# Placing the ninth tap's transposition directly behind the sixteen others of a chunk, in a deformable-convolution kernel

**Profiler page.** How to read it: one execution, slowest core, us unless ns; L and a number is a source line. 1 busy time by engine, 2 the same in 40 slices (tenths; PEclk the granted TensorE clock), 3 DMA queues, 4 the chain that set the end, 5 groups by cost and what they waited for, 6 DMA issues and landing times.

```text
span 273.2 us, 5575 instructions
## 1 busy us (share of the span) xinstructions
PE 241.6 (88%) x1944; PEld 209.2 (77%) x1944; DVE 214.5 (79%) x472; ACT 172.3 (63%) x364; POOL 168.4 (62%) x218
## 2 busy tenths in 40 slices
PE   2599998999989999998998999989999999999800
PEld 2487667799988789987998898989987776777600
DVE  5689555989897999559987779986488797699493
ACT  2478765979777978877789877857316406640140
POOL 8210499999767868786686996574910600937051
PEclk9999998899999999999999999999999999999965
DMA  7924777543443322333322333310000000000016
GB/s 216 374 68 150 222 258 240 164 151 124 135 140 126 126 96 75 108 117 108 106 98 86 107 124 126 104 45 0 2 0 0 2 1 0 0 0 2 5 50 262
DMA packets 25593, 28.13 MB, mean 103 GB/s; under 512 B 2509, under 2 KB 23613, under 8 KB 25560
## 3 DMA queue, kind: packets, MB, share of 16 engines
q1 hardware_dynamic: 24912, 25.95, 28.9%
q10 hardware_dynamic: 648, 1.76, 1.8%
HBM read 19.87 MB, written 6.78 MB: 98 GB/s over the span
## 4 chain that ended last, share of the span: by engine, by line
PE 59%; DVE 21%; ACT 9%; issue 4%; DMA 3%; POOL 1%; SPq 1%; POOLq 0%; DVEq 0%
PE PS L940 13%; PE PS L847 6%; PE PS L800 5%; PE PS L849 5%; PE PS L848 5%; PE PS L829 4%; DVE slo L1548 4%; PE PS L975 4%; PE PS L831 4%; PE PS L830 4%; DVE vlo L1559 3%; ACT vhi L1156 3%; PE PS L729 3%; DVE st L1447 2%; ACT shi L1144 2%
## 5 line engine op out<-in xcount | busy, mean ns | idle before, releaser
L583 POOL TENSOR_TENSOR vt<-rowm,hat 128x1026 f32<-128x1026 f32 x36 | 70.8, 1967 | 26.7 <-PE PS L809 25.2
L1559 DVE TENSOR_TENSOR vlo<-PS,vhi 128x576 fp32r<-128x576 f32 (+2 forms) x88 | 50.0, 588 | 18.1 <-ACT vhi L1156 17.8
L1156 ACT ACTIVATE vhi<-PS 128x576 fp32r<-128x576 f32 (+2 forms) x88 | 43.8, 523 | 19.6 <-PE PS L831 19.4
L1548 DVE TENSOR_TENSOR slo<-PS,shi 114x512 fp32r<-114x512 f32 (+1 forms) x68 | 43.2, 673 | 6.4 <-ACT shi L1144 6.1
L847 PE MATMUL PS<-vhi,wdhi 128*128 128x256 f32 x144 | 43.5, 302 | 1.1 <-ACT xb L1163 1.1
L829 PE MATMUL PS<-shi,patch 114*128 114x288 f32 (+1 forms) x136 | 43.2, 318 | 0.5 <-DVE omr L1822 0.3
L830 PE MATMUL PS<-slo,patch 114*128 114x288 f32 (+1 forms) x136 | 40.8, 300 | 0.0
L831 PE MATMUL PS<-shi,patch 114*128 114x288 f32 (+1 forms) x136 | 40.6, 298 | 0.0
L848 PE MATMUL PS<-vlo,wdhi 128*128 128x256 f32 x144 | 40.5, 281 | 0.0
L849 PE MATMUL PS<-vhi,wdlo 128*128 128x256 f32 x144 | 40.5, 281 | 0.0
L1144 ACT ACTIVATE shi<-PS 114x512 fp32r<-114x512 f32 (+1 forms) x68 | 36.7, 592 | 4.3 <-PE PS L800 3.7
(11 more groups left out here) (214 smaller groups left out, 513.1 us busy)
## 6 DMA issues: line engine op xcount, KB each, us to landing
patch<-xt SPq DMA_DIRECT2D x136, 114.0 KB
xt<-xtv SPq DMA_DIRECT2D x4, 1024.0 KB, 6.3
xs<-in_x SPq DMA_DIRECT2D x3, 512.0 KB, 7.9
wraw<-in_L_conv_w SPq DMA_DIRECT2D x2, 576.0 KB, 9.8
out<-xb SPq DMA_DIRECT2D x4, 256.0 KB, 2.6
wd_raw<-in_L_conv_weight ACTq DMA_DIRECT2D x1, 576.0 KB, 7.1
xs<-in_x SPq DMA_DIRECT2D x2, 256.0 KB, 4.0
omr<-omr SPq DMA_DIRECT2D x8, 64.0 KB, 4.4
```

Of the source, the lines that this page charges most:

```text
L583: g.tensor_tensor(vt[:, n % 2, :, :].rearrange("p t (r j) -> p t r j", r=WR), rowm[:, n % 2, :, :].unsqueeze(3).to_broadcast([P, TAPS, WR, ...
L1156: last = a.activation(places(vhi), src, ACT.Copy)
L1548: d.tensor_tensor(lo, src, hi, ALU.subtract).then_inc(slo_ok, 1 if pairs(n) == 2 else 3)
L1559: last = d.tensor_tensor(places(vlo), src, places(vhi), ALU.subtract)
```

**Old kernel.**

| | before |
|---|---|
| median of 3 runs | 274.92 us (273.96 to 276.36) |
| profiled execution | 274.98 us, span 273.2 us |
| PE busy | 241.6 us (88%) |
| DVE busy | 214.5 us (79%) |
| ACT busy | 172.3 us (63%) |
| POOL busy | 168.4 us (62%) |
| mean granted TensorE clock | 0.972 |
| chain that ended last | PE 59%, DVE 21%, ACT 9%, issue 4%, DMA 3% |

**Reference program.**

```python
om = conv3x3(xn, w_off) + b_off            # 27 channels: 9 dy, 9 dx, 9 masks
off_y, off_x, m = split(om, 3)
py = base_y + ky + off_y;  px = base_x + kx + off_x
sampled = bilinear(xn, py, px) * sigmoid(m)   # four corners per tap
out = einsum('bckhw,ock->bohw', sampled, weight) + bias   # 9 taps
out = groupnorm(out, groups=16) * gamma + beta
x = x + out
```

```python
out1 = relu(batchnorm(conv3x3(xn, ternary(w1))))
out2 = batchnorm(conv3x3(out1, ternary(w2)))
x = x + relu(out1 + out2)
```

**Modification.** In a slot whose `beside(n)` used nothing in bank 2, `turn_last_out(n + 2)` is now issued directly after `turn_pairs_out(n + 2)` and ahead of the second `combine` of the slot, where it stood behind it. In the other slots the order stays. No instruction is added or taken away.

```diff
                 if n and n + 2 < CHUNKS:
                     turn_pairs_out(n + 2)
+                    if not used:
+                        turn_last_out(n + 2)
                 if piece_at(n, 1):
                     combine(*piece_at(n, 1))
-                if n and n + 2 < CHUNKS:
-                    if used:
-                        pe.wait_ge(*used)
+                if n and n + 2 < CHUNKS and used:
+                    pe.wait_ge(*used)
                     turn_last_out(n + 2)
```

**Effect.** New time over old: 0.996, so close to no change.

| | before | after |
|---|---|---|
| median of 20 runs | 274.91 us (273.81 to 276.58) | 274.05 us (273.08 to 275.84) |
| ratio to before | 1 | 0.996 (95% interval 0.9945 to 0.9975) |
| profiled execution | 274.98 us, span 273.2 us | 273.3 us, span 271.5 us |
| PE busy | 241.6 us | 239.9 us |
| DVE busy | 214.5 us | 214.0 us |

The kernel is 0.86 us faster by the medians, 0.3%. The ratio, which is not exactly the quotient of the two medians, is 0.996, and its interval, 0.7 to 1.5 us faster, does not contain 1. The change is within 1%, as forecast, and about three times the 0.3 us that the sum gave, which lies outside the interval.

The account below looks back on a forecast made before the run. PE (TensorE) was taken to bound the kernel, busy 38.01 of 40 us in the loop's window; ten moved slots times 0.03 us give 0.3 us, so 274.9 - 0.3 = 274.6 us, range 273.6 to 275.7 us.

Parts of the forecast that it names:

- That TensorE bounds the loop and gains little: Loop window 60 to 100 us: PE busy 38.01 of 40 us; ten moved slots give 0.3 us, at most 1.0 us.
- That a moved turn saves a switch between transpositions and products: Ninth turn on PE: costs about 0.10 us alone, estimated 0.07 us behind the sixteen, so 0.03 us saved per slot.
- That ten slots would each keep this: Slots 2, 3, 4, 5, 7, 11, 25, 26, 27, 32: 0.03 us each, 0.3 us together.
- That GpSimd's gain has nearly nowhere to go: POOL's earlier `vt` leaves weights lying ready longer, since PE waited for `vt` only once, 0.3 us.
- The size of GpSimd's gain: POOL's waits on the ninth turn end some 0.7 to 0.9 us earlier per moved slot, up to 9 us in all.
- The strongest way to the other side: Earlier `vt` multiplications slow VectorE's copies; `slo` or `vlo` late, 0.3 us in ten slots: 277.9 us; slower over 1%: 0.04.

**Why the prediction was right in direction and too small in size.**

The forecast was 274.6 us, 0.3 us faster and within 1%; the medians of 20 runs each gave 274.91 us before and 274.05 us after, 0.86 us faster, ratio 0.996 (0.9945 to 0.9975). The main cause of that is not in the sum: 0.53 us come from one slot of the loop. In the loop, slot n samples chunk n and transposes ("turns") the weights `vt` of chunk n + 2 for nine taps, and the change issues the ninth turn earlier in the slots 2, 3, 4, 5, 7, 11, 25, 26, 27 and 32. In slot 7 the earlier ninth turn let GpSimd start and finish its multiplication of the next `vt` before VectorE reached a negation of two elements per partition, which the multiplication had been holding up and on which TensorE waits: the slot fell from 4.16 to 3.63 us. That the 0.3 us and the 0.86 us both lie within 1% does not bear out the sum; the range, 1.3 us down and 0.8 us up from the time before, was wide enough for a cause that the sum left out.

**That TensorE bounds the loop and gains little** held. 22 of the 31 slots from 2 to 32 kept their length within 0.02 us, and these slots together went from 132.17 to 131.35 us.

**That a moved turn saves a switch between transpositions and products** held, with a term somewhat too small. It was put at 0.03 us a slot, from 0.10 us for a ninth turn between products and an estimated 0.07 us behind the sixteen. Slots 3, 4 and 5 became 0.04, 0.06 and 0.06 us shorter (3.95 to 3.91, 4.31 to 4.25, 3.95 to 3.89), and one whose only change was this, slot 32, 0.06 us. By the traces a ninth turn between products costs TensorE about 0.11 us, and one directly behind the sixteen 0.06 us: the next product starts 0.68 instead of 0.60 us after the first turn, less 0.02 us at the step behind it.

**That ten slots would each keep this** did not hold. Slot 6 came out 0.13 us longer (4.29 to 4.42) after slots 2 to 5 had gained 0.23 us: VectorE did not come earlier with TensorE. A reduction of 1.34 us ended 0.62 us behind the slot's first turn before and 0.75 us after, and the `vlo` that the next sampling needs stands behind it. Slots 25 and 27 kept nothing, since TensorE then waits for VectorE at their end (0.57 instead of 0.50 us in slot 27). Slot 11 kept nothing either: the sampling behind its turns started 1.72 us after the first of them in both traces, so the moved turn only left a longer wait there, for which the trace names no engine. Slot 26 gained more, 0.16 us: its combine had waited 0.39 us for ScalarE to empty the bank, and the ninth turn now stands in that wait, where it costs nothing. With all turns but that of slot 7 moved the loop was 0.31 us shorter, close to the 0.3 us forecast, but by luck: it is made of other terms than ten times 0.03 us.

**That GpSimd's gain has nearly nowhere to go** is the step that failed. The sum looked only at whether TensorE waits for `vt`, and found 0.3 us. But when the multiplication runs also matters to VectorE. In slot 7 the negation took 0.69 us beside it and ended 0.02 us behind it; with the multiplication over, it took 0.16 us. TensorE's wait behind the negation fell from 0.89 to 0.41 us, and the slot from 4.16 to 3.63 us. Four runs bear it out in their traces. With only slot 7's turn moved, the slot took 3.65 us; with all turns but this one moved, 4.17 us. With all turns moved but the multiplication held where it had been, it took 4.13 us and the negation 0.66 us. With all turns in their old places and the negation done one slot earlier, it took 3.56 us. The times of whole kernels in these runs (ratios 0.9983, 0.9998, 0.9984 and 0.9993, each within about 0.002) are too coarse to show it by themselves, except that the 0.9998 (0.9984 to 1.0012) with slot 7 left out lies clear of the change's 0.996.

The size of GpSimd's gain was off too. It was put at up to 9 us of shorter waits for the ninth turn, and all such waits fell by only 1.3 us, from 25.2 to 23.9 us. Of the ten moved slots only four had had one, 0.46, 1.84, 0.29 and 0.49 us in slots 5, 7, 25 and 27; after the change slot 7 kept 1.07 us, the other three none, and slots 8 and 28 waited 0.24 and 0.46 us longer.

The Trainium skill states a rule that fits, in "SBUF — State Buffer", section "Who interferes with whom": VectorE and GpSimd share a pair of SBUF ports by an exclusive lock, which `tensor_scalar` with SBUF operands can need and `tensor_reduce` on this chip never does, and "Whoever issues first gets the shared pair for the whole instruction". The traces agree: in the three in which the `tensor_scalar` met GpSimd's multiplication it ended 0.02 to 0.03 us behind it, while the two `tensor_reduce` ahead of it took 0.35 us together both where the multiplication ran through them and where it ended within the first.

**The strongest way to the other side**, that earlier multiplications collide more with VectorE, named the right pair of engines but the wrong operations and the wrong sign. The copies that it named did not slow down: in slot 7 the two large `slo` copies took 1.28 us before, with the multiplication beside the last 0.91 us of them, and 1.28 us after, with it beside all of them. What had been held up was the negation. The multiplication, 0.76 us earlier in the slot, took that collision away, and the traces show none in its place that TensorE paid for: 22 of 31 slots did not move.

The wait that would have led there stood in the trace of before, in the same list of waits from which the 25.2 us and 0.3 us were read: TensorE had waited 0.9 us for a VectorE operation on 128x2 elements.

**What to carry to other kernels.**

When a change lets an engine off the critical path start earlier, look not only at who waits for its output but at what runs beside it: list TensorE's waits, take the operation that ended each, and see whether it took longer than its size warrants (here 0.69 us for two elements per partition) and what GpSimd did in that time. A gain in a pipelined loop reaches the end only from slots that don't run into another engine's wait; measure it slot by slot in the traces, where lengths repeat within 0.02 us in most slots while the kernel's time scatters by over 1 us. And a short, late VectorE operation on which TensorE waits is worth trying where GpSimd is not in a long multiplication: here that alone, with the turns in their old order, took slot 7 from 4.16 to 3.56 us.

**What the runs showed of the hardware.**

A `tensor_scalar` on 128x2 float32 in SBUF took 0.17 us with no GpSimd operation beside it (the negation done a slot earlier) and 0.66 to 0.69 us when it met a GpSimd `tensor_tensor` of 1.96 us in flight. Where it met only a GpSimd operation of 0.28 or 0.29 us with 0.13 or 0.15 us to go, it took 0.16 to 0.17 us. A smaller form shows it too: the two 6x6 `tensor_scalar` operations in the next slot took 0.22 and 0.21 us in the kernel with only slot 7 moved, where no GpSimd operation ran beside them, but 0.32 us each where the negation was done earlier and they met two GpSimd operations of 0.49 and 0.29 us; each ended 0.02 us behind the one it met. And a 128-wide transposition cost TensorE about 0.06 us behind other transpositions, 0.11 us between products, and nothing in the wait of slot 26.
